# An attention and mixture-of-experts layer: the loop over batches written out, and pieces of neighbouring batches at other steps

**Profile.** The page is one execution under the profiler, slowest core; times in us unless marked ns, Lnnn a source line. Parts: engine busy times, 40 slices in busy tenths (PEclk is TensorE's granted clock), DMA queues, the critical chain, the costliest instruction groups (busy, mean ns, idle before and its releaser), DMA issues.

```text
span 1028.1 us, 21427 instructions
## 1 busy us (share of the span) xinstructions
PE 880.0 (86%) x5894; PEld 394.9 (38%) x5895; DVE 658.8 (64%) x2196; ACT 664.2 (65%) x1044; POOL 272.0 (26%) x306
## 2 busy tenths in 40 slices
PE   3789998979897989799979897999999856999993
PEld 1223333333333333233333333343343333666662
DVE  8466675837583758375837583858573453777773
ACT  1598787848785878587848785878788601344441
POOL 1000212211221122012201221112120240888886
PEclk9799999989998999899979998999999956999998
DMA  4850101010101010101010101010000365566652
GB/s 123 270 174 3 48 1 49 6 46 1 49 6 46 1 49 11 41 1 49 11 41 1 49 6 46 1 49 14 31 22 22 104 192 153 98 106 102 103 99 32
DMA packets 58150, 57.97 MB, mean 56 GB/s; under 512 B 7632, under 2 KB 49632, under 8 KB 58000
## 3 DMA queue, kind: packets, MB, share of 16 engines
q1 hardware_dynamic: 41648, 40.78, 14.1%
q0 software_dynamic: 15024, 13.94, 7.4%
q10 hardware_dynamic: 1328, 1.47, 0.5%
HBM read 34.80 MB, written 22.40 MB: 56 GB/s over the span
## 4 chain that ended last, share of the span: by engine, by line
PE 61%; DVE 16%; issue 10%; ACT 8%; DMA 2%; SPq 1%; POOL 1%; DVEq 0%; ACTq 0%; POOLq 0%
PE pv L1235 19%; PE sc L1224 9%; PE sc L1408 7%; PE ps_a L1169 6%; ACT arena L555 5%; PE ps_c L1304 3%; PE ps_a L1185 2%; PE ps_c L1257 2%; ACT oT L579 2%; DVE ffn_t L882 2%; PE pv L1415 1%; PE ps_c L1422 1%; PE pv L1243 1%; PE ps_a L1422 1%; DVE place L866 1%
## 5 line engine op out<-in xcount | busy, mean ns | idle before, releaser
L555 ACT ACTIVATE arena<-sc 128x1024 f32<-128x1024 f32 x512 | 510.4, 1029 | 161.0 <-PE sc L1224 155.0
L1235 PE MATMUL pv<-arena,vx 128*16 128x512 f32 x2048 | 278.9, 617 | 0.8 <-ACT arena L555 0.8
L1224 PE MATMUL sc<-arena 32*128 32x512 f16 x1024 | 184.5, 395 | 44.9 <-issue 25.0
L1224 PEld LDWEIGHTS sc<-arena 32*128 32x128 f16 x1024 | 45.6, 91 | 252.5 <-issue 130.7
L525 POOL DMA_INDIRECT out<-o_tok,m_id x80 | 124.4, 1555 | 49.1 <-DVE o_tok L1102 33.6
L470 POOL TENSOR_SCALAR rstd_c<-mv_c 128x4 f32<-128x4 f32 x16 | 4.0, 249 | 378.8 <-DVE mv_c L818 378.8
L1408 PE MATMUL sc<-wgu,qk_sq 128*128 x160 | 88.0, 633 | 0.0
L493 POOL DMA_INDIRECT expert_rows<-rows,place_i x64 | 65.2, 1018 | 47.3 <-DVE place_i L876 32.7
L1169 PE MATMUL ps_a<-wT,hT 128*128 128x384 f32 x122 | 60.8, 583 | 6.6 <-DVE hT L708 6.6
L637 ACT ACTIVATE qk<-sc 128x256 f32<-128x256 f32 x80 | 30.8, 384 | 53.3 <-PE sc L1408 36.5
L713 DVE TENSOR_TENSOR qk<-ps_a,wn_all 128x256 f32<-128x256 f32 x61 | 25.6, 419 | 61.4 <-ACT qk_sq L560 61.4
(11 more groups left out here) (211 smaller groups left out, 1411.9 us busy)
## 6 DMA issues: line engine op xcount, KB each, us to landing
stack<-expert_rows SPq DMA_DIRECT2D x71, 130.0 KB, 2.1
mod_c<-mod_rows SPq DMA_DIRECT2D x16, 256.0 KB, 3.6
wgu<-in_L_ffn_routed_gate_w SPq DMA_DIRECT2D x1, 4096.0 KB, 16.8
wgu<-in_L_ffn_routed_up_w SPq DMA_DIRECT2D x1, 4096.0 KB, 28.1
out<-z SPq DMA_DIRECT2D x16, 256.0 KB, 4.2
expert_rows<-pad_rows SPq DMA_DIRECT2D x16, 130.0 KB, 3.8
mod_a<-mod_rows SPq DMA_DIRECT2D x15, 128.0 KB, 3.1
hT<-expert_rows SPq DMA_DIRECT2D x10, 130.0 KB
```

Of the source, the lines that this page charges most:

```text
L555: nc.scalar.activation(probs[s % NP], sc[s % 2][:, :], ACT.Exp, scale=c_reg).then_inc(exp_done, 1)
L1224: last = te.matmul(sc[s % 2][:, n * N:(n + 1) * N], qks[p][q, 1, g, t * 128:(t + 1) * 128], qks[p][q, 0, g, :], start=True, stop=True)
L1235: last = te.matmul(pv[g % 2][32 * j:32 * j + 16, :], vx[p][:, t, g * HG + j, :], probs[(2 * u + j // 2) % NP][:, j % 2 * N:(j % 2 + 1) * N ...
```

**Old kernel.**

| what | before |
|---|---|
| median of 3 runs | 1031.1 us (1029.23 to 1032.17) |
| the profiled execution: its time, its span | 1029.76 us, 1028.1 us |
| TensorE matmul busy | 880.0 us (86%) |
| TensorE weight load busy | 394.9 us (38%) |
| VectorE busy | 658.8 us (64%) |
| ScalarE busy | 664.2 us (65%) |
| GpSimd busy | 272.0 us (26%) |
| 512 exponentials on ScalarE | 510.4 us, 1029 ns each |
| chain that ended last | TensorE 61%, VectorE 16%, "issue" 10%, ScalarE 8% |

**Computes.**

```python
h = _layernorm(x) * (1 + ca) + sa
q = rms_norm(h @ Wq.T, qn_w); k = rms_norm(h @ Wk.T, kn_w); v = h @ Wv.T     # 16 heads of 8
attn = softmax(einsum('bhnd,bhmd->bhnm', q, k) * scale) @ v
x = x + ga * (attn @ Wo.T)
h = _layernorm(x) * (1 + cb) + sb
logits = h @ gate_w                                                        # 32 experts
top = argmax(logits); s = sigmoid(max(logits))
shared = (silu(h @ sgw) * (h @ suw)) @ sdw                                  # 128 -> 256 -> 128
routed = (silu(g) * u) @ rdw[top], with g, u = (h*s) @ rgw[top], (h*s) @ ruw[top]
x = x + gb * (shared + routed)
```

**Patch.**

- The loop over batches 2 to 13 is gone: all sixteen batches are written out in each engine's stream.
- The steps `s` at which pieces of the batch before and of the coming batch run are moved, on TensorE and ScalarE, and VectorE's order follows.
- The ranks of the tokens within their experts are made by 5 matmuls of up to 128 columns in place of 14 of 32 columns.
- The keys of the coming batch are copied into the stack by GpSimd, at a place between the pieces of the batch before; before, ScalarE copied them at steps 20 and 22. For the very first batch ScalarE still does it.
- The semaphore of the last projection counts each of its four tiles.

```diff
+        A_TRANSPOSE_SLOT = 0
+        PROJECT_SLOTS = (2, 4, 6, 9)
+        STACK_SLOTS = (25, 26, 27, 29)
+        EVACUATE_SLOTS = (9, 19, 25, 33)
+        OUT_SLOTS = (11, 20, 30, 34)
+        C_TRANSPOSE_O_SLOT, C_PROJECT_SLOT, C_TRANSPOSE_H_SLOT, C_COPY_H_SLOT = 6, 8, 15, 15
+        LOGIT_SLOTS = (17, 17, 17, 20)
+        COUNT_SLOT, SIGMOID_SLOT = 21, 23
         FFN_SLOTS = (18, 20, 22, 24)
-        STACK_SLOTS = (26, 27, 28, 29)
-        LOGIT_SLOTS = (17, 18)
-        PROJECT_SLOTS = (2, 4, 6, 9)
-        KEYS_SLOTS = (20, 22)
+        DOWN_SLOTS = (27, 27, 27, 27)
...
-        def batches(eng, attend):
-
-            attend(Step(0), 0, 2, True)
-            attend(Step(1), 1, 2, False)
-            with eng.Fori(0, (NB - 4) // 2) as i:
-                attend(Step(2, 2, i), 0, 2, False)
-                attend(Step(3, 2, i), 1, 2, False)
-            attend(Step(NB - 2), 0, 1, False)
-            attend(Step(NB - 1), 1, 0, False)
+        def batches(attend):
+
+            for n in range(NB):
+                attend(Step(n), n % 2, min(2, NB - 1 - n), n == 0)
...
+            def a_stack_keys(b):        # GpSimd
+
+                pool.wait_ge(a_qn, b.at(1, 1))
+                pool.wait_ge(a_stT, b.at(T, 0))
+                alone(pool)
+                for t in range(T):
+                    last = pl.tensor_copy(stack_parts(1, t, 0, 2), heads_of(t, 1).unsqueeze(2).to_broadcast([128, H, 2, DH]))
+                last.then_inc(a_stack_k, 1)
...
                 pl.tensor_copy(rows[:, :, D:2 * D], mod_c[:, 3:4, :].to_broadcast([128, T, D])).then_inc(c_rows, 1)
+                if nxt is not None:
+                    a_stack_keys(nxt)
                 pool.wait_ge(c_sig, b.at(1, 1))
...
-                    if s in (10, 18, 26):
-                        evacuate(b, (s - 10) // 8)
+                    if s in EVACUATE_SLOTS:
+                        evacuate(b, EVACUATE_SLOTS.index(s))
...
-                        if s in KEYS_SLOTS:
-                            n = KEYS_SLOTS.index(s)
-                            a_stack_keys(b.plus(1), range(2 * n, 2 * n + 2))
...
             def attend(b, p, later, first):        # VectorE
                 if later:
                     a_copy_hT(nxt)
                     a_copy_qkv(nxt, q, 0)
+                    a_copy_qkv(nxt, q, 1)
                 if not first:
                     normalise(prev, G - 1)
+                    c_copy_oT(prev)
                 if later:
-                    a_copy_qkv(nxt, q, 1)
                     a_copy_qkv(nxt, q, 2)
                 if not first:
-                    c_copy_oT(prev)
-                if not first:
                     c_residual(prev)
-                    c_center(prev)
                 if later:
                     a_copy_qkv(nxt, q, 3)
                 if not first:
-                    c_modulate(prev)
-                normalise(b, 0)
+                    c_center(prev)
                 if later:
                     a_sum_squares(nxt)
+                if not first:
+                    c_modulate(prev)
+                if later:
                     a_inverse_rms(nxt)
                     a_normed(nxt)
                 if not first:
                     c_ffn_act(prev, 0)
+                normalise(b, 0)
+                if not first:
                     c_route(prev)
+                    c_ffn_act(prev, 1)
                 if later:
                     a_stack_queries(nxt)
-                if not first:
-                    c_ffn_act(prev, 1)
-                    c_find_place(prev)
                 normalise(b, 1)
                 if not first:
                     c_ffn_act(prev, 2)
                 if later:
                     a_stack_low(nxt)
                 if not first:
-                    c_ffn_act(prev, 3)
-                if later:
-                    a_copy_stack(nxt, q, 0)
+                    c_find_place(prev)
...
-                for t in range(T):
-                    o = ps_c[:, t * E:(t + 1) * E]
-                    te.matmul(o, ones_b[:, :], counts[:, :], start=True, stop=False)
-                    for u in range(t):
-                        te.matmul(o, ones_b[:, :], onehot[:, u, :], start=False, stop=False)
-                    last = te.matmul(o, before[:, :], onehot[:, t, :], start=False, stop=True)
-                last.then_inc(c_rank, 1)
+                o = ps_c[:, 0:T * E].rearrange("p (t e) -> p t e", e=E)
+                te.matmul(o, ones_b[:, :], counts[:, :].unsqueeze(1).to_broadcast([128, T, E]), start=True, stop=False)
+                for u in range(T - 1):
+                    te.matmul(o[:, u + 1:, :], ones_b[:, :], onehot[:, u:u + 1, :].to_broadcast([128, T - 1 - u, E]),
+                              start=False, stop=False)
+                te.matmul(o, before[:, :], onehot[:, :, :], start=False, stop=True).then_inc(c_rank, 1)
```

More of the change, by code:

```diff
@@ L388, in attend @@
                     store_z(b.plus(-1))
-            batches(sp, attend)
+            batches(attend)
             def load_down(lo, hi):
@@ L472, in c_rstd_h, with c_make_rows @@
                 pl.tensor_tensor(rstd_c[:, :], rstd_c[:, :], neg_half[:, :], ALU.pow).then_inc(c_rstd, 1)
-            def c_make_rows(b):
+            def a_stack_keys(b):
[5 more added lines that the diff above has]
+                last.then_inc(a_stack_k, 1)
+            def c_make_rows(b, nxt):
                 need(pool, c_scat, b.at(16 * T, 0))
@@ L504, in attend @@
                     c_rstd_h(prev)
-                    c_make_rows(prev)
+                    c_make_rows(prev, b.plus(1) if later else None)
                     c_scatter(prev)
+                else:
+                    a_stack_keys(b.plus(1))
                 if later > 1:
                     a_rstd_h(b.plus(2))
-            batches(pool, attend)
+            batches(attend)
             b = Step(NB - 1)
             c_rstd_h(b)
-            c_make_rows(b)
+            c_make_rows(b, None)
             c_scatter(b)
@@ L560, in a_square, with a_stack_keys @@
                 nc.scalar.square(qk_sq[:, t, :], banks[t % len(banks)][:, 0:2 * D]).then_inc(a_sq, 1)
-            def a_stack_keys(b, tiles=range(T)):
+            def a_stack_keys(b):
                 act.wait_ge(a_qn, b.at(1, 1))
-                need(act, a_stT, b.at(T, 0))
-                for t in tiles:
+                for t in range(T):
                     last = nc.scalar.copy(stack_parts(1, t, 0, 2), heads_of(t, 1).unsqueeze(2).to_broadcast([128, H, 2, DH]))
-                if T - 1 in tiles:
-                    last.then_inc(a_stack_k, 1)
+                last.then_inc(a_stack_k, 1)
             def c_copy_hT(b):
@@ L601, in attend @@
                             a_square(b.plus(1), PROJECT_SLOTS.index(s))
-                        if s in KEYS_SLOTS:
-                            n = KEYS_SLOTS.index(s)
-                            a_stack_keys(b.plus(1), range(2 * n, 2 * n + 2))
                     if not first:
                         prev = b.plus(-1)
-                        if s == 15:
+                        if s == C_COPY_H_SLOT:
                             c_copy_hT(prev)
-                        if s == 2:
+                        if s == EVACUATE_SLOTS[G - 1] - PAIRS:
                             evacuate(prev, G - 1)
@@ L612, in attend @@
                             c_ffn_tanh(prev, FFN_SLOTS.index(s))
-                        if s == 21:
+                        if s == SIGMOID_SLOT:
                             c_sigmoid(prev)
-            batches(act, attend)
+            batches(attend)
             b = Step(NB - 1)
@@ L888, in c_shared @@
             def c_shared(b):
-                dve.wait_ge(c_down, b.at(1, 1))
+                dve.wait_ge(c_down, b.at(T, T))
                 v.tensor_tensor(tmp_c[:, :, :], ps_c[:, :].rearrange("p (t d) -> p t d", d=D),
@@ L997, in attend @@
                 if not first:
-                    c_ffn_act(prev, 3)
-                if later:
-                    a_copy_stack(nxt, q, 0)
+                    c_find_place(prev)
                 if first:
                     dve.wait_ge(x_rest, 16)
+                if not first:
+                    c_ffn_act(prev, 3)
                 if later > 1:
@@ L1005, in attend @@
                 if later:
-                    a_copy_stack(nxt, q, 1)
+                    a_copy_stack(nxt, q, 0)
+                if later > 1:
+                    a_center(b.plus(2))
                 if not first:
@@ L1009, in attend @@
                 if later:
+                    a_copy_stack(nxt, q, 1)
                     a_copy_stack(nxt, q, 2)
-                if later > 1:
-                    a_center(b.plus(2))
-                if later:
                     a_copy_stack(nxt, q, 3)
-                normalise(b, 2)
                 if later > 1:
                     a_modulate(b.plus(2))
+                normalise(b, 2)
                 if later:
                     slow_shift(nxt, q)
-            batches(dve, attend)
```

(41 more changed lines are left out.)

**Estimate beforehand.** The prediction took TensorE to bound the sixteen attention batches: 1031 us, less 37 for five backward jumps, less 10 for shorter waits on VectorE, gives 984 us, between 970 and 998.

**Outcome.** Slower: a run takes 10.3% more time than it did.

The changed kernel takes 1135.1 us (median of 4 runs, 1134.54 to 1140.31) against 1030.4 us for the kernel before (4 runs, 1029.23 to 1032.17). The ratio is 1.103, 95% interval 1.099 to 1.106: some 105 us slower. The span of the profiled execution is 1133.9 us.

The account below looks back on a forecast made before the run.

Parts of the forecast that it names:

- The backward jumps cost 7.5 us each, and five go.: TensorE at the batch loop's jumps back: 14.6 us against 7.1 in written code; removing five saves 37 us.
- I expect no hole in the new code.: TensorE at batch boundaries: batches 0, 1, 14 and 15, already written out, show no such hole, so none expected.
- The strongest way to the other side: Code fetching stalls TensorE at all 15 written-out boundaries: 75 us added, 1106 us; slower by over 0.3% had chance 0.04.
- The new steps act on TensorE's short waits for VectorE; I credit half of them, 10 us.: Waits for gated hidden values (10.1 us) and stacked copies (6.7 us) over eleven batches; half credited, some 10 us over 14.
- GpSimd copies may hold VectorE up; five rank matmuls save 0.1 us a batch.: Key copies on GpSimd beside VectorE may eat part of the credit; five rank matmuls for fourteen save about 0.1 us a batch.

**Why the prediction was wrong.**

**The main cause, outright.** VectorE's new order of pieces makes TensorE wait 7.0 us in every batch, and behind these holes TensorE's granted clock falls to half (0.85 in the mean over the batches, where the kernel with its old order written out has 1.00). A batch takes 58.0 us in place of 46.9. With VectorE's order alone put back into the changed kernel, it took 986.8 us in place of 1135.1.

**"The backward jumps cost 7.5 us each, and five go."** Right, and a little small. With nothing but the batches written out the kernel took 988.0 us in place of 1032.7: 44.7 us, 8.9 us a jump. The Trainium skill, page "Runtime: NRT & Kernel Launch", section "Instruction fetch mechanics", says that a taken branch to code outside the fetched window stalls until that code is brought in. That TensorE started nothing for some 5.2 us at each of the five jumps, and that written-out code has no such hole, agree with it; no run separated the fetching of code from the rest of what a jump does.

**"I expect no hole in the new code."** Right: no wait of TensorE is put down to issue after the change. The strongest way to the other side, that written-out code would show the hole of a jump at each of 15 batch boundaries, gave 1106 us, near the measured time, but that mechanism did not happen; it earns nothing from the nearness.

**"The new steps act on TensorE's short waits for VectorE; I credit half of them, 10 us."** This is the step that failed, by its sign. I took the waits that were there and assumed that new places could only shrink them. I did not follow, for a single piece, who in VectorE's new stream stands ahead of what TensorE needs next. Three places could be read from the whole diff of VectorE's stream:

- The shared result came to stand ahead of the second stack copy. It needs TensorE's last projection, and behind this projection TensorE needs the copy. So TensorE must sit through both operations of the shared result and the copy, 0.69 + 0.69 + 0.68 us: the hole of 2.20 us. With this piece alone moved back the kernel took 1059.0 us, 76 us less.
- The first head group came to stand behind the first activation. That one waits for TensorE's products of step 18 and ScalarE's tanh of them, while TensorE needs the head group at step 19: a hole of 1.65 us. With this moved back too it took 1005.6 us, 53 us less (49 by the ratios to the kernel before, as the two were timed on different chips).
- The rest of the order (the last activation stands behind the search for places, and the first stack transpose, which needs it, has moved from step 26 to 25) leaves holes of 2.25 and 0.92 us. Putting the whole order back brings 986.8 us, 19 us less (25 by the ratios). That was not split further.

Even in VectorE's old order the moved steps of TensorE and ScalarE did not shorten the waits for VectorE: the longest went from 0.6 us (written out, nothing moved) to 0.9, and a batch in the middle took 47.8 us in place of 46.9. So no run shows anything of the credit of 10 us.

**The price of a hole.** The two first pieces cost 5.4 and 3.5 to 3.8 us a batch for holes of 2.20 and 1.65 us. I had seen the slow stretch behind the jumps and priced it there, but gave the short waits no such price. Filling the holes with needless matmuls, with no dependence taken away, kept the granted clock at 1.00 and took 1059.0 to 1041.8 us (by the ratios 13 us less, not 17), although those matmuls were 3.1 us a batch longer than the holes. The Trainium skill, page "TensorE: Matmul & The Clock Gate", section "HAM oscillation — how this bites in real kernels", describes a kernel in which a wait that recurs throttles TensorE anew each time; the traces agree, with three stretches at 0.50 in each batch of the changed kernel.

**"GpSimd copies may hold VectorE up; five rank matmuls save 0.1 us a batch."** Both small, as said. In the traces the five rank matmuls take 0.38 us from first start to last end, the fourteen took 0.52. With the batches written out, the keys on GpSimd and the five rank matmuls, but the old order, the kernel took 985.2 us against 988.0 without these two, and the intervals of the two ratios overlap. VectorE is held up by GpSimd in one operation a batch, but by GpSimd's multiplication of the rows and not by the key copies: it was so before the change as well, and with VectorE's old order put back it cost nothing that the time shows. With the moved steps of TensorE and ScalarE on top the median was 986.8 us. So no part of the change but the loop's removal brought time that was measured, and the sum reads: 1032.7, less 44.7 for the jumps, less 1.2 (within the scatter) for keys, ranks and moved steps together, plus 148 for VectorE's order.

**What to carry to other kernels.**

When pieces are reordered on one engine of a pipeline that alternates between engines, go through each piece and ask what it waits for, and whether the piece behind it is one that the same producer needs next; if so, the producer pays for the whole detour, whatever the engine's busy share (VectorE was at 58%). Price a hole in TensorE's stream by the time of the products behind it too: read the granted clock of the stretches, not only the list of waits. And time the parts of a change apart: this one had 45 us of gain in it and 148 us of loss.

**What the runs showed of the hardware.**

A recurring hole of 1.65 us in TensorE's work, in a stretch that is otherwise dense, was followed by a granted clock of 0.50 (330 to 336 us), while TensorE had been at 1.00 ahead of it. Three such stretches, behind holes of 1.65, of 2.25 and 0.92, and of 2.20 us, came in each batch. In the kernel that was only written out, with no wait over 0.6 us, it was 1.00 from 162 to 725 us; with VectorE's old order and the moved steps, waits of up to 0.9 us went with 0.97. What decides between these was not isolated.

VectorE is slowed by GpSimd's work where the two meet: an operation that runs beside GpSimd's multiplication of the rows (1.09 us, 341.45 to 342.54 us) lasts about as long as that does. In the changed kernel it is one of the eight subtractions of a batch, 1127 ns where the others take some 281. In the kernel before it was another operation, an addition for the tokens' places:

```profile
L866 DVE TENSOR_TENSOR place<-place,first_row 128x128 f32<-128x128 f32 x11 | 11.6, 1054 | 0.0
```

In the changed kernel, where it runs apart from that multiplication, the addition takes 274 ns. With VectorE's old order put back the subtractions stay the long ones (388 ns in the mean) and the addition the short one (281 ns). So it is the moved steps that took this cost of some 0.8 us a batch from one operation to another; it is not a new one.
